# A transformer block on eight cores: another order of projections, weights split when due, centred down weights and a nine-step router

## What was changed

The projections come in another order, seven of k and q first (k(2,1) among them, q(1,0) later) and then V, whose weight chunks are waited for one by one; the tiles of x are transposed at given passes; the high and low halves of the later weights are made later; the copies into the stacks leave in an order of their own; the ring's units begin in the third V projection. In the second half the mean is taken out of the down weights (times -1) and no longer out of x2; the router is nine steps in place of fourteen, on negated logits, with `max` and `match_replace`; the first rows' down projection and router move from the tail into the last round.

```diff
-PROJ = [("k", 0, 0), ("k", 1, 0), ("k", 2, 0), ("k", 0, 1), ("q", 0, 0), ("k", 1, 1), ("q", 1, 0),
-        ("v", 0, 0), ("v", 1, 0), ("k", 2, 1), ("q", 2, 0), ("v", 2, 0), ("v", 3, 0),
-        ("k", 3, 0), ("k", 3, 1), ("q", 3, 0), ("v", 4, 0), ("v", 5, 0), ("v", 6, 0), ("v", 7, 0)]
+PROJ = [("k", 0, 0), ("k", 1, 0), ("k", 2, 0), ("k", 0, 1), ("q", 0, 0), ("k", 2, 1), ("k", 1, 1),
+        ("v", 0, 0), ("v", 1, 0), ("v", 2, 0), ("v", 3, 0), ("q", 1, 0), ("v", 4, 0), ("q", 2, 0),
+        ("k", 3, 0), ("v", 5, 0), ("v", 6, 0), ("q", 3, 0), ("v", 7, 0), ("k", 3, 1)]
-TILES_BEFORE = {0: range(0, 3), 1: range(TPC, TPC + 2), 2: range(TPC + 2, TT)}
+TILES_AT = {(0, 0): (0, 1), (0, 4): (2,), (0, 8): (3,), (0, 16): (4,), (1, 2): (5,), (1, 11): (6,), (2, 9): (7,)}
-ACT_NORMS = TPC
+ACT_NORMS = (4, 5, 6, 7)
+X_LOW_LAST = (2,)
-PIECES = [("k", 0), ("k", 1), ("k", 2), ("q", 0), ("q", 1), ("k", 3), ("q", 2), ("q", 3)]
-PLACES = (0, 1, 2, 3, 0, 1, 3, 0)
+PIECES = [("k", 0), ("k", 1), ("k", 2), ("q", 0), ("q", 1), ("q", 2), ("k", 3), ("q", 3)]
+PLACES = (0, 1, 2, 3, 0, 3, 2, 1)
-CUT_AFTER = {2: [("wv", 0)], 3: [("w", 4), ("wv", 1)], 4: [("wv", 2)], 5: [("w", 5), ("wv", 3)], 6: [("w", 6), ("w", 7)]}
+CUT_AFTER = {2: [("wv", 0), ("wv", 1)], 3: [("w", 4)], 4: [("wv", 2), ("wv", 3)], 10: [("w", 5)], 12: [("w", 6)],
+             15: [("w", 7)]}
-WO_LAST_STEP, X2T_STEP = LAST_ROUND + 15, LAST_ROUND + 19
+CENTRE_STEP, WO_LAST_STEP, X2T_STEP, DOWN_STEP = LAST_ROUND + 2, LAST_ROUND + 15, LAST_ROUND + 18, LAST_ROUND + 21
-ROOMS = {7: 3, 8: 4, 9: 2, 10: 2, 11: 4, 12: 4, 13: 2, 14: 2, 15: 2, 16: 4, 17: 4, 18: 4, 19: 4}
+ROOMS = {9: 6, 10: 6, 11: 2, 12: 5, 13: 3, 14: 2, 15: 2, 16: 6, 17: 1, 18: 6, 19: 3}
...
@@ sync: copies into the stacks
-            for n, u in enumerate(CUTS):
-                if n == 1:
-                    load_weight(5)
...
-                move_parts(u)
...
+            move_parts(0)
+            move_parts(1)
+            move_parts(3)
+            move_parts(4)
+            load_weight(5)
+            load_weight(6)
+            move_parts(2)
+            move_parts(6)
+            move_parts(5)
+            move_parts(7)
+            load_weight(7)
+            move_parts(8)
...
@@ vector: causal masks later, low halves of x in new places
-                if u == 4:
+                if u == 6:
                     causal_masks()
...
+            def centre_down():
+                dve.wait_ge(s_wmean, 1)
+                dve.tensor_tensor(out=down_c[:, :, :], in0=banks[:, LATE_BANK + 2, 0:ER + E].unsqueeze(1).to_broadcast([P, KC, ER + E]),
+                                  in1=down_sb[:, :, :], op=ALU.subtract).then_inc(s_down, 1)
...
@@ second_norm: x2 added in two halves, and no x2h
-                dve.tensor_scalar(x2h[:, i, :], x2[:, i, :], ln_mv[:, m, 0:1], None, ALU.subtract).then_inc(s_x2h, 1)
@@ router: after the logits (scaled by deviation, minus_rb added)
+                dve.tensor_reduce(least, logits, AX.X, ALU.min).then_inc(s_rt, 1)
+                dve.tensor_scalar(hs[:, i, :], late[:, 0:ER], deviation, -LORA_SCALE, ALU.mult, ALU.mult).then_inc(s_rt, 1)
+                dve.wait_ge(s_re, i + 1)
+                dve.max(top, expd).then_inc(s_rt, 1)
+                after(4)
+                dve.tensor_copy(pick[:, i, 0:2], top[:, 0:2]).then_inc(s_rt, 1)
+                dve.tensor_tensor(out=total, in0=top[:, 0:1], in1=top[:, 1:2], op=ALU.add).then_inc(s_rt, 1)
+                after(5)
+                dve.match_replace(rest, pick[:, i, :], expd, 0.0).then_inc(s_rt, 1)
+                after(6)
+                dve.reciprocal(inverse, total).then_inc(s_rt, 1)
+                after(7)
+                dve.tensor_tensor(out=chosen, in0=expd, in1=rest, op=ALU.subtract).then_inc(s_rt, 1)
...
@@ tensor: project
-                    if t == 0:
-                        pe.wait_ge(s_vlo, KC)
...
+                    if kind == "v" and t == 0:
+                        pe.wait_ge(s_vlo if b else s_vhi, k + 1)
...
@@ tensor: last round
+                if p == CENTRE_STEP:
+                    means_of_down()
                 if p == X2T_STEP:
                     transpose_x2(0)
+                if p == DOWN_STEP:
+                    experts_down(0)
...
@@ tensor: tail
-            experts_down(0)
+            transpose_gated(0)
             transpose_x2(1)
+            experts_up(0)
             experts_down(1)
-            transpose_gated(0)
-            experts_up(0)
             transpose_gated(1)
```

More of the change, by code:

```diff
@@ L212 @@
 LATE_BANK = 3
+X2T_BANKS = ((3, 3), (2, 4))
 O_BANK = 6
@@ L220, in up_bank @@
     return SPARE_BANK if n == len(UPS) - 1 else LATE_BANK + 2 * UPS[n][0]
-ROUTER_OPS, RT_SHIFTED = 14, 4
+ROUTER_OPS, RT_MIN = 9, 2
 IDENT_CONSTS, POOL_CONSTS = 4, 10
-VEC_CONSTS = 3 + E
+VEC_CONSTS = 5
 def moved_upto(n):
@@ L250, in block_kernel @@
         bv_col, rb_row = sb("bv_col", [P, KC]), sb("rb_row", [P, E])
-        rank = sb("rank", [P, E])
+        minus_rb, mean_w = sb("minus_rb", [P, E]), sb("mean_w", [P, P])
+        pick = sb("pick", [P, QT, E])
         ln_stat = sb("ln_stat", [P, 2, 6])
@@ L299, in block_kernel @@
         lb_sb = sb("lb_sb", [P, D])
+        down_c = sb("down_c", [P, KC, ER + E])
         hw = sb("hw", [P, QT, ER])
+        hs = sb("hs", [P, QT, ER])
         hwT = sb("hwT", [P, QT, P])
@@ L386, in mask_rows, with move_parts @@
                              q_rows[:, :].unsqueeze(1).to_broadcast([TT, HT, NQ])).then_inc(s_rows[t], 16)
-            def move_parts(u):
-                kind, t, c = PROJ[u]
-                n = CUTS.index(u)
+            def move_parts(n):
+                kind, t, c = PROJ[CUTS[n]]
+                if t == 2:
+                    sp.wait_ge(s_xh, len(DVE_NORMS))
+                    sp.wait_ge(s_xh_late, len(ACT_NORMS))
+                if t == 3:
+                    sp.wait_ge(s_whi, len(PIECES))
+                    sp.wait_ge(s_wlo, len(PIECES))
+                    sp.wait_ge(s_vhi, KC)
+                    sp.wait_ge(s_vlo, KC)
                 b = n % SB
@@ L402, in _ @@
             load_weight(4)
-            for n, u in enumerate(CUTS):
-                if n == 1:
-                    load_weight(5)
[L406 to L419, removed]
-                move_parts(u)
[L421 to L424, removed]
+            move_parts(0)
[10 more added lines that the diff above has]
+            move_parts(8)
+            sp.wait_ge(s_pool, POOL_CONSTS - 2)
+            sp.wait_ge(s_masks, 2)
+            mask_rows(0)
             load_max_rows(sp, 0)
+            for n in range(9, NSPLIT):
+                move_parts(n)
             for t in range(1, NT):
@@ L481, in wv_low @@
                                    op=ALU.subtract).then_inc(s_vlo, 1)
-            for i in range(TPC):
+            for i in range(3):
                 inverse_deviation(i, i + 1)
             weight_low(0)
+            inverse_deviation(3, 4)
             inverse_deviation(4, 5)
@@ L558, in _ @@
             xT_high(0)
+            weight_high(0)
             xT_high(1)
-            weight_high(0)
             xT_high(2)
@@ L565, in _ @@
             normalise_x(5)
+            weight_high(2)
+            weight_high(3)
+            part_1(0)
+            xT_high(4)
             normalise_x(6)
-            part_1(0)
+            xT_high(5)
+            part_2(0)
             normalise_x(7)
[L569 to L572, removed]
             part_1(1)
             xT_high(6)
+            part_2(1)
             xT_high(7)
-            part_2(1)
-            weight_high(3)
             for u in range(2, NPROJ):
@@ L632, in _ @@
                 if p == X2T_STEP:
-                    copy_x2T(0)
+                    copy_x2T(0, 0)
+                    copy_x2T(0, 1)
             def router_exp(i):
-                act.wait_ge(s_rt, i * ROUTER_OPS + RT_SHIFTED)
-                act.activation(rt[:, 3, i, :], rt[:, 2, i, :], ACT.Exp).then_inc(s_re, 1)
+                act.wait_ge(s_rt, i * ROUTER_OPS + RT_MIN)
+                act.activation(rt[:, 1, i, :], rt[:, 0, i, :], ACT.Exp, bias=rs[:, 0, i:i + 1], scale=-1.0).then_inc(s_re, 1)
             def copy_hwT(i):
@@ L641, in copy_hwT @@
                 act.activation(hwT[:, i, :], banks[:, LATE_BANK + 2 * i, 0:P], ACT.Copy).then_inc(s_hTc, 1)
+            router_exp(0)
             copy_out(NO - 1)
             copy_att(len(ATTS) - 1)
-            router_exp(0)
-            copy_x2T(1)
             copy_hwT(0)
+            copy_x2T(1, 0)
+            copy_x2T(1, 1)
             router_exp(1)
@@ L655, in _ @@
             dve.memset(mb[:, :], 0.0).then_inc(s_vec, 1)
-            for e in range(E):
-                dve.memset(rank[:, e:e + 1], float(E - e)).then_inc(s_vec, 1)
+            dve.memset(pick[:, :, :], -1.0).then_inc(s_vec, 1)
+            dve.memset(mean_w[:, :], 1.0 / D).then_inc(s_vec, 1)
             def moments(src, m):
@@ L682, in normalise_x @@
                 dve.wait_ge(s_rstd, inverted(i))
```

(96 more changed lines are left out.)

46 lines of the change are left out of this document (14 added, 32 removed).

## What the kernel has to compute

```python
x = x + attn(layernorm(x), Wq, bq, Wk, bk, Wv, bv, Wo, bo)   # x: 2 x 1024 x 512, f32
x = x + ffn(layernorm(x), router_w, router_b, A, Bm)

def attn(x, ...):                     # 32 heads of 16
    q, k, v = x @ Wq.T + bq, x @ Wk.T + bk, x @ Wv.T + bv
    scores = where(causal, q @ k.T / 4, -inf)
    return softmax(scores) @ v @ Wo.T + bo

def ffn(x, ...):                      # 8 experts of rank 16, top 2
    probs = softmax(x @ router_w.T + router_b)
    topv, topi = top_k(probs, 2)
    w = scatter(topv / sum(topv))     # N x 8
    h = einsum("nd,erd->ner", x, A) * w[:, :, None]
    return einsum("ner,eor->no", h, Bm) * 0.5
```

## Baseline

| | |
|---|---|
| time, median of 3 (lowest to highest) | 182.79 us (182.54 to 183.35) |
| profiled execution's own time / its span | 182.91 us / 181.2 us (core 1, the slowest) |
| spans of the eight cores | 178.4 to 181.2 us |
| TensorE matmul busy | 150.4 us, 83% |
| VectorE busy | 116.0 us, 64% |
| ScalarE busy | 78.5 us, 43% |
| GpSimd busy | 46.2 us, 26% |
| chain that ended last | TensorE 54%, VectorE 19%, ScalarE 9%, sync queue 5%, DMA 4% |

### Its profile

The page is one execution under the profiler, slowest core; times in us unless marked ns, Lnnn a source line. Parts: engine busy times, 40 slices in busy tenths (PEclk is TensorE's granted clock), DMA queues, the critical chain, the costliest instruction groups (busy, mean ns, idle before and its releaser), DMA issues.

```text
span 181.2 us, 3535 instructions; the slowest of 8 cores (178.4 to 181.2 us)
## 1 busy us (share of the span) xinstructions
PE 150.4 (83%) x1320; PEld 100.0 (55%) x1320; DVE 116.0 (64%) x309; ACT 78.5 (43%) x150; POOL 46.2 (26%) x110
## 2 busy tenths in 40 slices
PE   0468998904299999988999999999998899999564
PEld 0367986802166756765665556555655566665512
DVE  4698366892057497488779999989993311313871
ACT  2315656643031321241117574757678665760110
POOL 4545424983020000000001322222232540240200
PEclk9999999995559999999999999999999999999755
DMA  6899345686581164275346318000000000000003
GB/s 151 228 304 277 106 127 150 168 176 198 119 227 45 37 159 93 56 208 162 56 58 109 115 49 309 0 5 1 4 4 1 4 2 4 0 4 0 0 2 116
DMA packets 15929, 17.36 MB, mean 96 GB/s; under 512 B 2656, under 2 KB 12384, under 8 KB 15656
## 3 DMA queue, kind: packets, MB, share of 16 engines
q1 hardware_dynamic: 15912, 17.14, 35.7%
HBM read 7.93 MB, written 0.52 MB: 47 GB/s over the span
## 4 chain that ended last, share of the span: by engine, by line
PE 54%; DVE 19%; ACT 9%; SPq 5%; DMA 4%; issue 4%; POOL 3%; ACTq 0%; DVEq 0%
PE banks L989 11%; PE banks L934 10%; PE banks L1038 10%; PE banks L1023 7%; PE banks L993 6%; DVE junk L730 5%; PE banks L1046 4%; DMA ks<-in_x 3%; DVE rest L776 3%; SPq L398 3%; DVE split L783 2%; ACT split L544 2%; ACT split L550 2%; DVE mx L733 2%; ACT pt L627 2%
## 5 line engine op out<-in xcount | busy, mean ns | idle before, releaser
L627 ACT ACTIVATE pt<-banks 128x512 f32<-128x512 f32 (+3 forms) x72 | 40.6, 599 | 19.4 <-PE banks L1023 18.7
L730 DVE CUSTOM_DVE_ANT_0 junk<-banks,strip 128x512 bf16<-128x512 f32 x64 | 42.7, 686 | 4.5 <-PE banks L934 4.4
L934 PE MATMUL banks<-ks,qs 96*128 96x512 bf16 x96 | 36.3, 394 | 7.6 <-DMA qs<-split 5.5
L503 POOL TENSOR_SCALAR_AFFINE_SELECT pt<-pt 32x128 f32<-32x128 f32 x64 | 19.5, 309 | 86.4 <-ACT pt L627 85.4
L1023 PE MATMUL banks<-qs,ks 106*128 106x128 bf16 (+7 forms) x288 | 27.1, 219 | 1.5 <-ACT pt L627 1.3
L1023 PEld LDWEIGHTS banks<-qs,ks 106*128 106x128 bf16 x288 | 20.3, 98 | 11.1 <-ACT pt L627 3.6
L1038 PE MATMUL banks<-pt,vg 128*32 128x128 f32 (+7 forms) x576 | 23.4, 279 | 0.5 <-POOL pt L503 0.4
L733 DVE TENSOR_REDUCE mx<-banks 128x1 f32<-128x512 f32 x32 | 22.0, 687 | 1.9 <-PE banks L934 1.9
L934 PEld LDWEIGHTS banks<-ks,qs 96*128 96x128 bf16 x96 | 9.2, 98 | 24.8 <-issue 14.9
L783 DVE TENSOR_TENSOR split<-rest,split 128x512 bf16<-128x512 f32 (+1 forms) x12 | 11.1, 921 | 12.6 <-ACT split L550 12.2
L989 PE MATMUL banks<-wv_hi,xT_hi 128*128 128x512 f32 x32 | 13.3, 524 | 4.7 <-POOL wv_lo L480 4.7
(11 more groups left out here) (96 smaller groups left out, 200.1 us busy)
## 6 DMA issues: line engine op xcount, KB each, us to landing
ks<-split SPq DMA_DIRECT2D x48, 128.0 KB, 2.4
ks<-in_x SPq DMA_DIRECT2D x8, 256.0 KB, 6.5
qs<-split SPq DMA_DIRECT2D x24, 64.0 KB, 2.0
ks<-in_wk SPq DMA_DIRECT2D x4, 256.0 KB, 6.6
ks<-in_wq SPq DMA_DIRECT2D x4, 256.0 KB, 6.0
ks<-in_wv SPq DMA_DIRECT2D x1, 1024.0 KB, 11.1
wo_sb<-in_wo SPq DMA_DIRECT2D x1, 1024.0 KB, 6.8
ks<-k_rows SPq DMA_DIRECT2D x4, 160.0 KB
```

The lines of the kernel that those rows point to most:

```text
L503: pool.affine_select(out=blk, in_=blk, compare_op=ALU.is_ge, fill=0.0, base=0, pattern=[[0, HG], [1, OWN]], channel_multiplier=-1).then_in ...
L627: act.activation(dst, src, ACT.Exp, scale=Q_SCALE).then_inc(s_exp, 1)
L730: dve.tensor_tensor_reduce(junk[:, AT[x] % RING, :], ring_bank(x), strip[:, :], 1.0, LOW, ALU.add, ALU.max, dst).then_inc(s_emptied, 1)
L934: pe.matmul(bank, qs[0:TERMS, t, j, i * P:(i + 1) * P], ks(t)[0:TERMS, j, c * CH:(c + 1) * CH], start=True, stop=True).then_inc(s_filled, 1)
```

## Forecast, written ahead of the run

TensorE, nearly standing still from 37 to 48.8 us, was taken to hold the kernel up; gains of 9.5 + 1.5 - 2 + 0.2, about 9 us, gave 173.6 us, between 170.5 and 178.

## Timing with the edit

New time over old: 0.934, so faster.

The changed kernel took 171.47 us, the median of 4 runs (169.38 to 172.2), beside 182.66 us before: 11.2 us less, a ratio of 0.934 with a 95% interval of 0.923 to 0.945. The ratio, and each ratio in the table further down, is that of the fast executions alone, so it differs a little from the quotient of the medians. The profiled execution took 171.4 us, with a span of 169.3 us on core 3, the slowest; the eight spans go from 163.6 to 169.3 us, wider than before.

What follows compares the result with a forecast made beforehand.

Steps and rivals of the forecast that it cites:

- the front: Up to the start of the rounds of attention: 9.5 us gained, 1.5 more by the clock, 2 off for VectorE.
- q(0,0) should land near 45 us, V 0 from about 38 us: Before the first score unit: q(0,0) lands near 45 instead of 48.5 us, V 0 and V 1 run ahead; 9.5 us gained.
- Two waits make the hole: TensorE, 37 to 48.8 us: waits of 4.72 us for V's low weight halves and 5.54 us for copied head terms.
- The queue's order, the forecast's main lever: Sync queue: k(2,0) goes behind the copies of k(0,1) and q(0,0), so q(0,0) lands near 45 instead of 48.5 us.
- The clock should partly go as well, 1.5 us: TensorE, 48 to 56 us: the clock of 0.62 should partly go, for 1.5 us gained.
- TensorE is 97% busy, so the gain should carry: Later, from 110 to 130 us: TensorE is 97% busy, so the gain made earlier should carry.
- Off 2 us for VectorE, which shares 41 items among eleven projections: Projections: 41 ring items, some 34 us of VectorE in 36 of TensorE, for which 2 us are taken off.
- The way to 184 us, with VectorE as the bound: Rival, from 45 us on: VectorE bounds, the ring stalls TensorE, the clock drops again; 184 us; chance of slower 0.04.
- The tail comes to 0.2 us: Tail: 0.8 us from the router, 1.2 from transposing x2 in halves, 1.8 off for work added to TensorE's stream.

## Looking back

### Why the prediction came near, and where its steps failed

The forecast was 173.6 us (170.5 to 178); the kernel took 171.47 us, 11.2 less than before. Direction and place were right. The sum came near by luck, as two misses stood against each other: the front (all up to the start of the rounds of attention) gained twice what was forecast, 17.9 us against 9, and a third of that was given back later, of which nothing had been forecast. With one cause of that loss taken out the kernel took 167.1 us, below the range.

**The main cause.** In the kernel before, TensorE stood 4.7 and 5.5 us between 37 and 49 us and then worked at a clock of 0.62. Behind that stood one sync queue and two engines that work in order. The last copies that the first score unit needs, those of the projection q(0,0), left the queue only from 43.4 us. (A unit is one matmul of scores, of which VectorE takes the row maxima.) A late weight's load left behind them, and ScalarE stood 8.2 us at it, with VectorE's cuts of projections and its maxima of the units behind ScalarE. The units wait for VectorE in a ring of three PSUM banks, and when it is full TensorE stands too. The change takes all of it away together: at the start of the rounds of attention, where the same work is done in both, the cores are 17.9 us ahead (77.5 against 95.4 us). One part alone does little: in the kernel before, moving the units behind V 0 and V 1 gave 0.4%, sending the copies of k(2,0) behind those of k(0,1) and q(0,0) made it 1.1% slower although the first unit came 3.8 us sooner (TensorE then stood inside the ring, and the clock fell a second time), and units and late weights together gave 1.8%. Taken out of the changed kernel, the copies' order cost 4.0 us (2.0 of them by the start of the rounds), the new front stage 3.7 us (3.6) and the units' place 2.7 us (3.3). These don't add up to one sum, as each is measured with the others in place. At the start of the rounds they make about 9 of the 17.9 us; the new order of the projections and the later cutting of the late weights were never put back by themselves, so the other half is not divided between them and what the parts do together.

**"q(0,0) should land near 45 us, V 0 from about 38 us": wrong in size.** The copies of q(0,0) left at 32.0 us and landed near 37.7, and V 0, the first projection of V, began at 34.3 us. The step counted only k(2,0) and two weight loads out of the queue's way. It left out the front stage, the tiles of x transposed amid the passes and the halves cut as they are due, to which it gave no price at all. With the old stage alone put back V 0 began at 37.9 us and the kernel took 175.1 us. It also missed that the queue is fed earlier: the copies leave back to back from 17.85 us, where before they started at 21 us.

**"Two waits make the hole": true but not whole.** The rows named the last releaser of TensorE. ScalarE's wait for the weight, hidden behind them, ended at 50.9 us, two microseconds after TensorE's, and takes their place where they go; with the units alone moved, and with the copies alone, ScalarE was released at 51.7 and 50.4 us and TensorE stood behind it inside the ring. The queue's order, the forecast's main lever, has no worth by itself in the kernel before.

**"The clock should partly go as well, 1.5 us": right in kind, too small.** TensorE ran at 1.00 from 40 to 56 us instead of 0.52 and 0.62. The Trainium skill, page "TensorE: Matmul & The Clock Gate", Part 1 (the HAM clock gate), has the clock halved when the array has been idle and given back by activity; the traces agree, 0.52 at these waits, 0.57 behind the wait that came back with the old order of the copies, and 1.00 where there is none. Not every wait costs clock: one of 1.28 us at 79 us in the changed kernel was followed by half the clock on six cores, and by 1.00 on two.

**"TensorE is 97% busy, so the gain should carry": failed.** From the start of the rounds to the last unit all cores took 40.0 us before, and 44.3 to 49.5 us after. Two things gave it back. The copies of the row maxima that the second round of attention needs stood in the sync queue behind mask rows, the core's own rows of x and the bias, which before had left 4.7 us before the maxima were ready. Now the maxima were ready at 89.4 us on the slowest core and sent at 94.5, TensorE waited 4.0 us for them, and the clock was 0.69 from 100 to 110 us. With that load moved ahead alone the kernel took 167.1 us, 4.3 less (2.0 on the median core). Faster work upstream had turned a queue with slack into a wait. In that kernel the stretch still took 42.5 to 45.0 us, so about 4.5 us of the loss are left. No run took them out, but its trace divides them. On the one core whose clock stayed at 1.00 the stretch took 42.5 us; where the clock was 0.83 from 80 to 90 us it took 43.7 to 44.1, and where it was 0.66, 44.8 to 45.0. So 2.5 us are lost without the clock, and up to 2.5 more with it. Most of the 2.5 lies at the start of the rounds. The projection k(3,1) is now the last, VectorE stands 2.7 us for ScalarE's part of it and takes the maxima of waiting units only afterwards, and TensorE is busy 2.9 us of the first 5.0 instead of 4.8.

**"Off 2 us for VectorE, which shares 41 items among eleven projections": not seen among the projections.** TensorE waited 0.7 us there for maxima of the ring, and 2.4 us later, in the rounds; over the whole kernel 3.1 us, against 2.4 before. The way to 184 us, with VectorE as the bound, did not come about.

**"The tail comes to 0.2 us": too small.** The forecast had 0.8 us for a shorter router, 1.2 for transposing x2 (x after attention) in halves without its mean, and 1.8 off for work added to the last round. The tail is 3.7 us shorter, and the added means and down projection cost 1.4 us in the last round, for 2.3 us; the changed kernel with the old tail and last round took 173.64 us, 2.2 more. No run divides them further; by the traces the router's steps gave 1.2 us. From the sum of x2 to the router's first step it is 3.1 us instead of 5.9 on the slowest core before, where the down projection between them took 2.18 us for the same eight matmuls that take 1.09 after, as the clock had fallen. On a core before that kept its clock (core 0) the stretch was 5.2 us, so about 2 us come with the transposition and the moved work, and 0.8 with the clock.

### What to carry to other kernels

Before a wait is costed, look what ends next to it on the other in-order engines: here an 8 us wait of ScalarE for a weight stood hidden behind TensorE's 5.5 us, and neither of the two parts moved alone removed the hole. A shared DMA queue has to be read as a schedule: its copies go out at their place in the program, so list for each what is ready when. And when a front stage gets 18 us shorter, check which later transfers had slack only because of it, above all small ones that stand behind bulk loads.

### What was new about the hardware

Six copies of 64 KB leave the sync queue back to back in 3.7 us, 0.6 us each, while each lands in 2.0 us (median) and the next leaves without waiting for it; so the issue, not the movement, sets the pace of such copies. The Trainium skill, page "DMA: Bandwidth & Descriptors", section "Issuing engines are not separate DMA queues", calls the sequencer's issue time "usually small relative to the DMA itself"; with copies of this size the trace differs, and the trace decides.

The row-maxima copies of 4 KB landed in 1.7 us (median), and the latest of a core took 3.2 to 6.5 us in the changed kernel, where two of them leave right behind 768 KB (the core's rows of x and the bias) and the 1 MB of the output weights leaves after them. The Trainium skill, page "DMA: Bandwidth & Descriptors", section "Queues, rings and completion order", has each DMA engine take its descriptors in the order of its ring; the late landing agrees with that. The wait it made differed from core to core, 1.0 to 4.0 us, for the same program.

The same sixteen matmuls of probabilities by V took 1.02 us at full clock in the kernel before and 1.83 us in the changed kernel at the halved clock (0.50 from 82.5 to 85 us), behind a wait of 1.28 us and two shorter ones; first before (its timeline at 99 us), then after (at 83 us):

```profile
99.48 1.02 PE L1038 MATMUL banks<-pt,vg 128*32 128x256 f32 x16
```

```profile
83.93 1.83 PE L1061 MATMUL banks<-pt,vg 128*32 128x256 f32 x16
```

A clock lost in a short gap is paid again in the work behind it. Whether it is lost differed from core to core for the same gap and the same 2.9 us of work in the 5.0 us around it: on two of the eight cores the clock stayed at 1.00.
